# Other PSUM banks in the attention's tail, and four pieces of work moved between attentions

### What does this kernel compute?

```python
x = x + 0.5 * ffn(layernorm(x))       # layer 0
x = x + attn(layernorm(x))            # recurrence
x = x + 0.5 * ffn(layernorm(x))       # layer 1

def ffn(x):                           # 16 heads of 16
    q, k, v = heads(x@Wq.T+bq), heads(x@Wk.T+bk), heads(x@Wv.T+bv)
    q = (q/norm(q) + query_embedding) * softplus(temperature)
    h = softmax(q@k.T / 4) @ v
    gates = softmax(h@Wr.T + br)      # 15 routed gates, top 3 kept
    sw = softmax(h@Ws.T + bs)         # 2 shared gates
    return (h * masked_gates(gates, sw).sum(-1)) @ Wp.T + bp

def attn(x):
    n = rms(x); k, v, r = n@Wk.T, n@Wv.T, sigmoid(n@Wr.T)
    wkv = scan over time: state + eu*k*v; state = ew*state + k*v
    x = x + mixer_scale * ((r*wkv) @ Wo.T)
    h = leaky_relu(rms(x) @ Wfc.T, 0.5)
    return x + mlp_scale * (h*h @ Wmlp.T)
```

### What does the change do?

Five things move:

- In the tail, turns 1, 3 and 11 go to bank 3 and projections 5, 9, 11 to bank 1 and 7 to bank 2. The waits of `turn`, `back` and `project` follow: some are dropped and others name the reader of the bank that is now reused.
- The rows of ones in `k6` are no longer written by two memsets of GpSimd, one after the other, but by two DMAs from a tile of ones.
- `late(3)` moves from the end of the recurrence into layer 1, behind the scaling of the first queries.
- `first_rms(b, 2)` moves from ahead of `turned(12)` to behind `turned(15)`; ScalarE's guess for it follows `turned_back(12)`.
- `add_mix(0)` moves ahead of the two weighings of chunk 1.

```diff
         def turn_bank(t):
-            return 1 if t < EARLY else t % 2
+            if t < EARLY:
+                return 3 if t in (1, 3, 11) else 1
+            return t % 2
+
+        def y_bank(t):
+            if t < EARLY:
+                return {5: 1, 7: 2, 9: 1, 11: 1}.get(t, 3)
+            return (7, 1)[t % 2]
...
         # sync, ffn
+                sp.wait_ge(xn_ready, (s + 1) * C)
+                waited(sp)
+                for pair in range(2):
+                    row = rest_rows(pair * LOW).stop - SHIFT
+                    sp.dma_start(k6[row:row + SHIFT, LOW * S:2 * LOW * S].rearrange("r (n t) -> r n t", t=CH),
+                                 ones[row:row + SHIFT, :].unsqueeze(1).broadcast_to([SHIFT, LOW * S // CH, CH]))\
+                      .then_inc(rows_in, 16)
                 store_k_lead(0)
...
         # gpsimd, ffn
                 gp.memset(v_all[:, :, :, HD:VE], 1.0).then_inc(v_ones, 1)
-                for pair in range(2):
-                    row = rest_rows(pair * LOW).stop - SHIFT
-                    gp.wait_ge(v_ones, ONES * s + 1 + pair)
-                    waited(gp)
-                    gp.memset(by_half[row:row + SHIFT, 0, 1, :], 1.0).then_inc(v_ones, 1)
...
         # scalar, ffn
                 def read_y(t):
-                    bank = 3 if t < EARLY else LAST_Y[t % 2]
+                    bank = y_bank(t)
...
                     gather_k(b, 0, 0)
+                turned_back(EARLY)
+                if layer == 0:
                     rms_guess(b, 2, ms_ready, rms_ready)
-                turned_back(EARLY)
-                if layer == 0:
                     gather_k(b, 0, 1)
...
         # vector, ffn
                 scaled(0, 0)
                 scaled(0, 1)
+                if layer == 1:
+                    normalise(b, x_res, xn_late, C - 1, s)
                 part("k", 0, 0)
...
                     first_norm(b, 2)
-                    first_rms(b, 2)
...
                 turned(14)
                 turned(15)
                 if layer == 0:
+                    first_rms(b, 2)
                     return gates_in, gates, seam
...
         # vector, recurrence
                 first_rms(b, 3)
+                add_mix(0)
                 weigh(1, 0)
                 weigh(1, 1)
-                add_mix(0)
...
                 add_out(3)
-                late(3)
...
         # tensor, ffn
                 def turn(t):
                     if t < EARLY:
                         pe.wait_ge(o_copied, NC - C + t // TPC + 1)
                     if t == 0:
                         pe.wait_ge(max_free, RING - 1)
-                    else:
-                        pe.wait_ge(hn_ready, s * KT + (t if t <= EARLY else t - 1))
+                    elif t == 8:
+                        pe.wait_ge(y_read, s * KT + 6)
+                    elif t == 11:
+                        pe.wait_ge(y_read, s * KT + 7)
+                    elif t >= 2:
+                        pe.wait_ge(hn_ready, s * KT + (t - 1 if t == 3 or t > EARLY else t))
+                    if t == EARLY + 1:
+                        pe.wait_ge(y_read, s * KT + EARLY)
...
                 def back(t):
+                    if t == 8:
+                        pe.wait_ge(y_read, s * KT + 8)
...
                 def project(t):
                     pe.wait_ge(ht_sb, s * TURNS + t // 2 + 1)
-                    if t >= 1:
-                        pe.wait_ge(y_read, s * KT + (t if t <= EARLY else t - 1))
-                    bank = 3 if t < EARLY else LAST_Y[t % 2]
+                    if t == 0:
+                        pe.wait_ge(hn_ready, s * KT + 4)
+                    elif t == 5:
+                        pe.wait_ge(hn_ready, s * KT + 8)
+                    elif t == 8:
+                        pe.wait_ge(hn_ready, s * KT + EARLY)
+                    elif t <= 4:
+                        pe.wait_ge(y_read, s * KT + t)
+                    elif t in (6, 10, 11) or t > EARLY + 1:
+                        pe.wait_ge(y_read, s * KT + t - 1)
```

More of the change, by code:

```diff
@@ L260, in build @@
         per_attention = range(xt_ps.num, mrow_in.num + 1)
-        v_ones, attn_done = sem("v_ones"), sem("attn_done")
+        v_ones, rows_in, attn_done = sem("v_ones"), sem("rows_in"), sem("attn_done")
         ms_ready, ms2_ready = sem("ms_ready"), sem("ms2_ready")
@@ L279, in build @@
         NCONST = 24
-        ONES = 3
         TAIL = NC * U - U - LEAD
@@ L287, in build @@
         TURN_STEPS = (1, 2, 3, 4, 6, 7)
-        LAST_Y = (7, 1)
         assert U + LEAD >= TURN_STEPS[-1] + 8 and 2 * len(TURN_STEPS) == EARLY
@@ L496, in ffn @@
                 waited(sp)
+            sp.wait_ge(setup_done, 1)
             with sp.Fori(0, B) as b:
@@ L743, in ffn @@
                     gather_k(b, 0, 0)
-                    rms_guess(b, 2, ms_ready, rms_ready)
                 turned_back(EARLY)
                 if layer == 0:
+                    rms_guess(b, 2, ms_ready, rms_ready)
                     gather_k(b, 0, 1)
@@ L1620, in ffn @@
                 pe.wait_ge(rest_in, PAIR_IN * (C + 1))
-                pe.wait_ge(v_ones, ONES * (s + 1))
+                pe.wait_ge(v_ones, s + 1)
+                pe.wait_ge(rows_in, (s + 1) * 32)
                 def turn(t):
@@ L1650, in project @@
                     pe.wait_ge(ht_sb, s * TURNS + t // 2 + 1)
-                    if t >= 1:
-                        pe.wait_ge(y_read, s * KT + (t if t <= EARLY else t - 1))
-                    bank = 3 if t < EARLY else LAST_Y[t % 2]
+                    if t == 0:
[8 more added lines that the diff above has]
+                        pe.wait_ge(y_read, s * KT + t - 1)
                     for kt in range(KIN):
-                        last = pe.matmul(ps[:, bank, 0:NOUT], h_t[:, t % TURNED, kt, :], wprs[:, kt, :],
+                        last = pe.matmul(ps[:, y_bank(t), 0:NOUT], h_t[:, t % TURNED, kt, :], wprs[:, kt, :],
                                          start=kt == 0, stop=kt == KIN - 1)
```

### What did one profiled run look like?

The page is one execution under the profiler, slowest core; times in us unless marked ns, Lnnn a source line. Parts: engine busy times, 40 slices in busy tenths (PEclk is TensorE's granted clock), DMA queues, the critical chain, the costliest instruction groups (busy, mean ns, idle before and its releaser), DMA issues.

```text
span 7065.6 us, 121816 instructions
## 1 busy us (share of the span) xinstructions
PE 6802.9 (96%) x47616; PEld 2392.7 (34%) x47616; DVE 6194.6 (88%) x12036; ACT 4741.3 (67%) x5911; POOL 208.3 (3%) x73
## 2 busy tenths in 40 slices
PE   6999999999899999999989999999999999999999
PEld 3222463223422246322342224622233222462223
DVE  7999759998799975999879997599978999659997
ACT  3777636777477763677747776377774777637776
POOL 0000000000000000000000000000000000000000
PEclk9999999999999999999999999999999999999999
DMA  5000011000400001100040000210104000021100
GB/s 161 19 19 1 1 55 54 19 19 13 132 19 19 1 1 56 53 19 19 13 132 19 19 1 1 68 41 19 31 10 123 19 19 1 1 74 35 32 19 13
DMA packets 186391, 242.94 MB, mean 34 GB/s; under 512 B 15553, under 2 KB 164033, under 8 KB 185793
## 3 DMA queue, kind: packets, MB, share of 16 engines
q1 hardware_dynamic: 185792, 234.91, 12.0%
HBM read 124.75 MB, written 109.05 MB: 33 GB/s over the span
## 4 chain that ended last, share of the span: by engine, by line
DVE 67%; PE 27%; issue 2%; ACT 2%; SPq 0%; DMA 0%; POOL 0%; DVEq 0%; ACTq 0%; POOLq 0%
DVE pmax L1048 62%; PE ps L1568 5%; PE ps L1601 5%; PE ps L1426 4%; PE ps L1792 3%; PE ps L1590 2%; PE ps L1655 2%; PE ps L1451 1%; PE ps L1466 1%; ACT work L667 1%; PE ps L1631 1%; PE ps L1508 1%; PE ps L1408 1%; PE ps L1417 1%; DVE mrow L1040 1%
## 5 line engine op out<-in xcount | busy, mean ns | idle before, releaser
L1048 DVE TENSOR_REDUCE pmax<-ps 128x1 f32<-128x512 f32 x8192 | 5102.5, 684 | 96.7 <-PE ps L1590 51.5
L667 ACT ACTIVATE work<-ps 128x1024 f32<-128x1024 f32 x4096 | 3997.8, 1021 | 1190.8 <-PE ps L1568 1178.3
L1568 PE MATMUL ps<-work,k 64*128 64x512 bf16 (+1 forms) x16384 | 3189.7, 380 | 3.0 <-ACT work L667 1.1
L1590 PE MATMUL ps<-k,work 64*128 64x512 bf16 x8192 | 2781.5, 384 | 78.1 <-DVE pmax L1048 77.1
L1601 PE MATMUL ps<-work 128*32 128x512 f32 x16384 | 2181.9, 605 | 1.8 <-ACT work L667 1.8
L1568 PEld LDWEIGHTS ps<-work,k 64*128 64x128 bf16 (+1 forms) x16384 | 969.2, 94 | 2079.4 <-ACT work L667 1497.0
L1590 PEld LDWEIGHTS ps<-k,work 64*128 64x128 bf16 x8192 | 746.2, 93 | 1306.5 <-DVE pmax L1048 1032.2
L1601 PEld LDWEIGHTS ps<-work 128*32 128x32 f32 x16384 | 322.1, 108 | 494.2 <-issue 487.8
L1792 PE MATMUL ps<-wmlp,work 128*128 128x256 f32 x1024 | 223.7, 379 | 0.0
L1426 PE MATMUL ps<-work,wfc 128*128 128x512 f32 x512 | 222.3, 592 | 0.0
L599 ACT ACTIVATE work<-ps 128x512 bf16<-128x512 f32 x216 | 123.0, 598 | 142.4 <-PE ps L1508 83.1
(11 more groups left out here) (148 smaller groups left out, 3388.7 us busy)
## 6 DMA issues: line engine op xcount, KB each, us to landing
q_lead<-work SPq DMA_DIRECT2D x128, 256.0 KB, 2.8
k<-k_lead SPq DMA_DIRECT2D x48, 512.0 KB, 6.5
work<-q_lead SPq DMA_DIRECT2D x48, 512.0 KB, 11.4
k_lead<-work SPq DMA_DIRECT2D x64, 256.0 KB, 2.8
q_rest<-work SPq DMA_DIRECT2D x64, 256.0 KB, 2.6
k_lead<-stage_words SPq DMA_DIRECT2D x64, 256.0 KB, 3.4
k<-k_rest SPq DMA_DIRECT2D x48, 256.0 KB, 7.8
work<-q_rest SPq DMA_DIRECT2D x48, 256.0 KB, 12.8
```

The costliest lines, as they stand in the source:

```text
L667: act.activation(prob[:, g % 2, 2 * half:2 * half + 2, :], ps[:, E_BANK + 2 * half:E_BANK + 2 * half + 2, :], ACT.Exp)\
L1048: ve.tensor_reduce(pmax[:, at:at + 1], ps[:, bank, :], AX.X, ALU.max).then_inc(max_free, 1)
L1568: return pe.matmul(ps[:, E_BANK + 2 * (h % LOW) + h // LOW, :], k6[rows, at_k:at_k + P], q6[rows, at_q:at_q + CH], start=not rest, stop=bo ...
L1590: pe.matmul(ps[:, bank, :], q6[lead_rows(h), at_q:at_q + P], k6[lead_rows(h), at_k:at_k + CH], start=True, stop=True).then_inc(max_ready, 1)
```

### What were the times without the change?

| what | value |
|---|---|
| time, median of 3 runs | 7064.18 us (7059.12 to 7064.48) |
| the profiled execution: its own time, its span | 7067.39 us, 7065.6 us |
| granted TensorE clock, mean | 0.990 |
| busy: PE, DVE, ACT, POOL | 6802.9, 6194.6, 4741.3, 208.3 us |
| chain that ended last: DVE, PE, ACT | 67%, 27%, 2% |
| PE busy, 752 to 800 us (first tail, 48 us) | 44.13 us |
| PE busy, 850 to 870 us (first recurrence, 20 us) | 17.60 us |
| PE busy, 1010 to 1030 us (first start of layer 1, 20 us) | 17.05 us, clock 0.91 |

### Did it help?

Change in run time: -1.1%.

The changed kernel takes 6988.42 us, median of 4 runs (6986.15 to 6989.99), against 7063.91 us before (7059.12 to 7064.48): a ratio of 0.9894, 95% interval 0.9881 to 0.9906. It is 75.5 us faster; 51 were forecast, and the time lies 8.6 us under the forecast range. The profiled execution has a span of 6988.2 us, 77.4 us less than before.

A forecast was written before the change was run, and what follows sets the result against it. VectorE's maxima were taken to bound the untouched main loop, and nearly always busy TensorE the stretches between attentions. Gains of 30, 7, 8 and 10 us sum to 55, taken as 51: 7013 us, between 6997 and 7036.

The forecast's parts named there:

- the discount: Whole sum: some of the 55 us comes back as waits on VectorE or ScalarE's ordered copies, so 51 is taken.
- the start of layer 1: Second layer's start: last norm leaves the turned queries' 3.0 us wait and GpSimd's memsets go; 2.5 x 4 = 10 us.
- The step that failed: Eight attention tails: more banks remove nearly all of TensorE's 2.2 and 1.6 us waits; 3.8 x 8 = 30 us.
- The pair behind layer 0's tail: Behind the first layer's tail: VectorE's norm moved behind the first turned-back pair saves its wait, 1.7 x 4 = 7 us.
- The first mix ahead of a weighing: Recurrence: transposes no longer wait for the first mix's sum behind two weighings; about 2.1 x 4 = 8 us.
- a faster Newton step: Second layer's start: the step taking 2.03 us beside GpSimd's memsets, 0.20 elsewhere; part of the 10 us there.
- the strongest way to lose: Tails: late VectorE, ScalarE's guesses delay exponentials 5 us each; 15 us net loss, 7079 us; slower by over 0.2%: 0.03.

### Why was the prediction right on the direction and too low on the size?

The forecast was 7013 us, 6997 to 7036; measured were 6988.4. The main cause of the gain is the one it named: in each tail (the last 21 steps of an attention, eight times) TensorE stood in front of a bank that had to be read first. With the banks alone changed the kernel took 7016 us against 7063, and each of its eight tails fell by 5.4 us, 43.3 in all. Between the two profiled executions lie 77.4 us, 26.4 more than the 51 forecast: the tails gave 13.3 more than their term, a higher granted clock that was not in the sum about 14.8, the discount that was taken off 4 and the end of layer 0's tail 0.7, while the recurrence gave 5.6 less and the start of layer 1 0.8 less.

**The step that failed: 3.8 us a tail, 30 us in all, from the waits' rows.** The forecast took TensorE's waits for the projections' one bank (2.2 us in the first tail) and the turns' one bank (1.6 us) as the whole price. A wait's row counts the time in which no matmul is recorded, and a stall costs more: a turn of four transposes took 0.66 us behind a wait and about 0.42 as a continuation, and a projection that had waited 0.62 us cost 0.86. Seven stalls with 3.8 us of waiting cost 5.41 us: TensorE's busy time, too, fell by 1.61 us in each tail, from 48.44 to 46.83, with the same instructions. With only turns 1 and 3 moved to another bank, which takes away two of them (0.81 and 0.37 us of waiting, 1.18 together), every tail was 1.62 us shorter.

Where the extra 0.2 us goes is read from the records and was not tried by itself. Without the wait the projection's first product starts 0.17 us before the record of the transposes ahead of it ends, and a wait, which is counted from that end, takes this overlap away without counting it. The four products are 0.07 us longer behind the wait, where their first weight load starts with the end of the wait and not beside the transposes. So the exposed load shows as the smaller part at most. The Trainium skill, TensorE: Matmul & The Clock Gate, "The mechanism", says that TensorE pulls a weight load ahead of matmuls in flight if it goes to other row groups or to the background weight buffer; the trace agrees that a load can start early (at 771.74 us, beside transposes that run from 771.42 for 0.60 us). The Trainium skill, Perfetto Trace Analysis, "Tensor Engine Instruction (MATMUL, LD_WEIGHTS)", says that the end of a matmul in the profile is worked out and not observed; so the gap between two records is no exact price, and here steps from start to start are what added up.

**The pair behind layer 0's tail: 1.7 us each forecast, 1.93 measured.** TensorE waited 1.7 us to turn the first result back, because VectorE did a norm first. With that norm moved behind, the stretch lost the wait and 0.2 us more, for the same reason as in the tail.

**The first mix ahead of a weighing: 2.1 us each, 8 in all. Wrong in its mechanism.** The forecast moved the first mix's sum ahead of two weighings so that the transposes need not wait for it. Their wait of 2.1 us did go, but TensorE then stands 2.36 us later, ahead of the second mix. TensorE, ScalarE and VectorE in the changed kernel, first recurrence, three timelines (L1418 are the transposes, L1427 the mix, L819 the squares of the sum, L582 the copies of the transposes, L1272 the end of the second weighing):

```profile
859.21 1.04 PE L1418 MATMUL ps<-ident,work 128*128 128x128 f32 x8
...
862.60 5.41 PE L1427 MATMUL ps<-ao,work 128*128 128x256 f32 x16 [2.36 <-ACT work L582]
```

```profile
859.41 0.60 ACT L790 ACTIVATE work<-ps 128x512 f32<-128x512 f32 x1 [1.13 <-PE ps L1436]
859.90 0.41 ACT L819 ACTIVATE work<-k 128x256 f32<-128x256 f32 x1
...
861.50 1.05 ACT L582 COPY work<-ps 128x512 f32<-128x512 f32 x2
```

```profile
860.69 0.98 DVE L1272 SCALAR_TENSOR_TENSOR work<-work 128x512 f32<-128x512 f32 x1
```

The transposes are ready at 860.25, but ScalarE's program has an exponential (L790) and the four squares in front of the copies, which start at 861.50; the mix follows at 862.60. ScalarE's order is not all of it: the mix needs the second weighing too, which now stands behind the sum and ends at 861.67. Copies done earlier could have saved 862.60 - 861.67 = 0.9 us at most (an estimate; it was not tried). At full clock the old order has waits of 2.15 and 0.92 us here, and the new one the 2.36: the reordering moved most of the waiting, and the stretch is 0.6 us shorter, not 2.1. It showed -10.7 us in the traces because the kernel before had 6.8 us at half clock in each of the four, and the changed one 3.4, 3.4, 0 and 0: a term that came out near its forecast for another reason.

**The start of layer 1: 2.5 us each, 10 in all. Right in size and in the norm's part; the memsets had little part in it.** The forecast took the last norm out of the chain that the turned queries waited 3.0 us for, and counted on a faster Newton step (a step of VectorE's norm of the queries) without the memsets. At full clock this stretch takes 84.76 to 84.86 us in kernels with the old order and 82.38 to 82.75 in the changed one: 2.3 us each, 9 in all. VectorE's timeline after, where the scaling (L991) now ends ahead of the norm (L946), and TensorE's:

```profile
1007.40 0.20 DVE L954 TENSOR_SCALAR newton<-newton 128x64 f32<-128x64 f32 x1
...
1008.14 1.29 DVE L991 TENSOR_TENSOR st_words<-ps,rnorm 128x512 f32<-128x512 f32 x2
...
1010.14 1.38 DVE L946 TENSOR_SCALAR work<-x_res,mv,rstd 128x256 f32<-128x256 f32 x4
```

```profile
1012.27 0.59 PE L1518 MATMUL ps<-work,neg_ident 128*128 128x512 bf16 x2 [1.30 <-DVE work L971]
```

The wait of 3.0 us is gone, and part of it is back: the norm now stands ahead of VectorE's casts, and TensorE waits 1.30 us for one of them at a place where it did not wait before. The forecast had left room for that by counting 2.5 us. The Newton step fell from 2.03 to 0.20 us, as forecast, but the memsets need not go for that: with the memsets put back into the changed kernel it stays at 0.20, since they start only behind the norm, which now comes later. The DMAs in their place add some 0.3 us; what they would do alone was not tried.

**What was not in the sum: the granted clock.** TensorE's clock records stand at 1.2 GHz, half of its 2.4, for 141.5 us of the profiled execution of the kernel before and for 100.7 us of that of the changed one. It is not one execution's chance: the mean granted clock was 0.990 or 0.991 in all 12 executions of the kernel before that were taken beside the experiments, and 0.992 or 0.993 in the four of the changed kernel. Stretches that neither kernel changed show it plainly. Behind layer 1's tail, windows of before and then of after (stretch and its length, busy us of PE, PEld, DVE, ACT and POOL with instructions, granted clock, DMA share, GB/s):

```profile
1786.00:1790.00 4.00, 3.28 (x15) 3.05 (x16) 3.27 (x12) 0.59 (x1) 0.00 (x0) 0.63 1.02 341
```

```profile
1768.00:1772.00 4.00, 3.37 (x20) 2.69 (x21) 3.90 (x14) 1.04 (x3) 0.00 (x0) 1.00 1.02 341
```

The same instructions, behind the same waits of 1.26 and 1.00 us, ran at 0.63 on average in one and at full clock in the other, and the stretch took 13.2 and 11.9 us. Of the 77.4 us between the spans, 43.3 are the tails', 7.7 the end of layer 0's, 2.4 the recurrence's and 9.2 the start of layer 1's at equal clock. What is left, 14.8 us, is put down to the clock by subtraction: 0.36 us for each of the 40.7 us less at half clock, where the stretch just shown lost 1.3 us for 3.4 (0.39). For layer 1's start it may be the change's doing: the clock fell at 1022.5 us of the kernel before, 0.6 us after the wait of 2.95 us that the change takes away, all 12 starts in the three kernels measured with the new order ran at full clock, and only 3 of 12 in the three with the old one. For the recurrence and the end of layer 1 it isn't settled: the same code shows anything from 0 to 6.8 us at half clock there, in kernels that differ elsewhere.

**The discount.** From the forecast's sum of 55 us four were taken off for waits that would come back on VectorE or ScalarE. In the tail none came back, and the strongest way to lose that it named, exponentials held up by late guesses, didn't show: the last 8 steps of the tail are as long as before, to 0.01 us. Where something did come back, in the recurrence, it was 1.5 of the 2.1 us.

### What carries over to other kernels?

A wait of the busiest engine is priced from start to start: compare the instructions behind it with the same instructions where nothing was waited for, and add the difference, here 0.2 us on waits of 0.1 to 0.9. When a wait is taken away in a program of several engines in order, look at the very next wait and at what the other engines have queued ahead of it: here spare banks removed theirs altogether, and two reorderings moved part of theirs. A gain of a few us in a stretch is believed only beside the granted clock of that stretch, and a control kernel that doesn't touch it shows how much of it moves by itself.

### What did the runs show of the hardware?

A Newton step of 64 elements on VectorE took 2.03 us beside a GpSimd memset of 2 x 4096 elements, and 0.20 us elsewhere. That memset (one of two, 7.13 us together from 1016.41) had started before the step did, at 1017.94, and the step ended at 1019.97, where the first memset's 3.5 us are over. The Trainium skill, SBUF — State Buffer, "SBUF: two separate sides", says that VectorE's two-port modes and GpSimd share a port pair as a lock, which the one that starts first holds for its whole instruction. The row agrees with it if the step runs in such a mode, which no run here shows. Casts from PSUM beside the same memsets, put back into the changed kernel, kept their 0.69 us, so not every VectorE instruction pays.

In the recurrence the same instructions get from 0 to 6.8 us at half clock. What that costs differs from place to place: 3.4 us at half cost 1.3 us behind layer 1's tail (13.2 against 11.9) and 0.9 to 1.2 us in the recurrence (67.43 against 66.52, 68.34 against 67.13). The Trainium skill, TensorE: Matmul & The Clock Gate, "Terms", gives half of the throttled time as the penalty, which would be 1.7 us, an estimate from that page; the rows here are lower.
